# Two operations of a two-layer recurrent block move from VectorE to ScalarE: the state save of a scan and the last step of a layer norm

### Which function is being tuned?

```python
deltaA = jnp.exp(delta[..., None, None] * A[None, None])
deltaB_u = delta[..., None, None] * B_sel[:, :, None, :] * u[..., None]
def step(h, inp):
    a_t, bu_t, c_t = inp
    h = a_t * h + bu_t
    y_t = jnp.einsum('bdn,bn->bd', h, c_t)
    return (h, y_t)
...
h = jnp.einsum('btd,hd->bth', x, absmean(W_fc))
h = jax.nn.gelu(h, approximate=False)
h = layernorm(h, ln_w, ln_b)          # (h - mu) * rsqrt(var + eps) * w + b
return jnp.einsum('bth,dh->btd', h, absmean(W_proj))
```

### Which lines change?

The copy of the scan's last column into the state tile, and the scaling by weight and bias that ends the normalisation of a hidden block, are given to ScalarE. Their waits and their places in the program's order stay as they were.

```diff
-                        t_sv = p.op("vector", lambda e, j=j, i=i, n=n:
-                                    e.tensor_copy(st[i][:, n:n + 1],
-                                                  ht[j][:, 511:512]),
+                        t_sv = p.op("scalar", lambda e, j=j, i=i, n=n:
+                                    e.copy(st[i][:, n:n + 1],
+                                           ht[j][:, 511:512]),
                                     waits=[t_h])
                         state_tok[(c, i, n)] = t_sv
                         sv_guard[j] = t_sv
...
-                    t3 = p.op("vector", lambda e, m=m, j=j: e.tensor_scalar(
-                        hnb[j][:, :], hta[j][:, :], lnw[:, m:m + 1],
-                        lnb[:, m:m + 1], ALU.mult, ALU.add),
+                    t3 = p.op("scalar", lambda e, m=m, j=j: e.activation(
+                        hnb[j][:, :], hta[j][:, :], AF.Identity,
+                        scale=lnw[:, m:m + 1], bias=lnb[:, m:m + 1]),
                         waits=[t2, tok_ln, hn_store[j]])
```

### What does the profiler show before the change?

The page is one execution under the profiler, slowest core; times in us unless marked ns, Lnnn a source line. Parts: engine busy times, 40 slices in busy tenths (PEclk is TensorE's granted clock), DMA queues, the critical chain, the costliest instruction groups (busy, mean ns, idle before and its releaser), DMA issues.

```text
span 18009.4 us, 119812 instructions; the slowest of 8 cores (17926.6 to 18009.4 us)
## 1 busy us (share of the span) xinstructions
PE 10224.0 (57%) x39884; PEld 3789.6 (21%) x39884; DVE 5037.2 (28%) x7592; ACT 4806.5 (27%) x6001; POOL 112.5 (1%) x215
## 2 busy tenths in 40 slices
PE   0036777777304987979879789641333323333367
PEld 0012111111001433434334334210100001000023
DVE  0001000000122010010100100013988888888810
ACT  0012777777400011110111111111332223222300
POOL 0000000000010000000000000000000000000000
PEclk9987888888656998989999899865555555555587
DMA  9963000000123343433434334321011100111032
GB/s 117 117 121 88 8 9 8 8 11 8 53 90 120 137 140 124 154 124 132 147 124 156 124 123 153 111 75 60 19 35 35 35 30 23 36 35 35 21 111 85
DMA packets 698333, 1415.04 MB, mean 79 GB/s; under 512 B 264738, under 2 KB 387747, under 8 KB 627892
## 3 DMA queue, kind: packets, MB, share of 16 engines
q1 hardware_dynamic: 670612, 1216.52, 21.1%
q0 software_dynamic: 27120, 190.85, 6.7%
HBM read 1278.52 MB, written 292.18 MB: 87 GB/s over the span
## 4 chain that ended last, share of the span: by engine, by line
PE 46%; DVE 22%; SPq 10%; DMA 9%; issue 8%; ACT 4%; DVEq 1%; POOL 0%; ACTq 0%; POOLq 0%
PE pl L1029 10%; PE pl L1003 10%; SPq L125 8%; DVE s_ht L1480 7%; DVE s_bu L1474 4%; PE pl L723 4%; DVE s_cht L1495 3%; PE pl L697 3%; PE pl L1063 3%; PE pl L960 3%; PE pl L969 2%; PE pl L729 2%; DMA tz_b<-wfcm 2%; DMA tz_b<-wprojT 2%; SPq L123 2%
## 5 line engine op out<-in xcount | busy, mean ns | idle before, releaser
L711 ACT ACTIVATE c_at<-pl,c_cpool 128x1024 f16<-128x1024 f32 x2048 | 2086.1, 1192 | 629.4 <-PE pl L703 627.1
L1003 PE MATMUL pl<-d_hin,d_whb 128*128 128x512 bf16 x8192 | 1769.4, 379 | 8.9 <-DVE d_hin L987 8.9
L1029 PE MATMUL pl<-d_hmid,d_whb 128*128 128x512 bf16 x8192 | 1769.4, 379 | 8.3 <-ACT d_hmid L1015 8.3
L1084 DVE TENSOR_TENSOR d_g<-pl,d_w3sbc 128x512 f32<-128x512 f32 x64 | 39.0, 681 | 4434.5 <-PE pl L1063 4434.5
L1538 PE MATMUL pl<-f_hh,c_onescol 128*1 128x512 bf16 x256 | 129.0, 504 | 1985.5 <-ACT f_hh L1531 1985.5
L1480 DVE TENSOR_TENSOR_SCAN s_ht<-s_at,s_st,s_bu 128x512 f32<-128x512 f32 x896 | 1150.1, 1284 | 97.1 <-DVE s_bu L1474 4.1
L1469 ACT ACTIVATE s_at<-s_dl,s_A 128x512 f32<-128x512 f32 x1024 | 704.5, 717 | 1607.0 <-DVE s_ht L1480 1604.5
L697 PE MATMUL pl<-c_q,c_k 64*128 64x512 bf16 x2048 | 847.7, 426 | 389.7 <-DMA c_q<-q_scr 389.7
L1003 PEld LDWEIGHTS pl<-d_hin,d_whb 128*128 128x128 bf16 x8192 | 801.0, 98 | 977.3 <-issue 12.7
L1029 PEld LDWEIGHTS pl<-d_hmid,d_whb 128*128 128x128 bf16 x8192 | 801.0, 98 | 976.7 <-issue 12.0
L723 PE MATMUL pl<-c_at,c_v 128*65 128x512 f16 x2048 | 833.2, 407 | 219.0 <-ACT c_at L711 99.1
(11 more groups left out here) (188 smaller groups left out, 9514.7 us busy)
## 6 DMA issues: line engine op xcount, KB each, us to landing
d_whb<-h1m SPq DMA_DIRECT2D x256, 1024.0 KB, 5.5
d_whb<-h2m SPq DMA_DIRECT2D x256, 1024.0 KB, 5.5
d_w1b<-w1m SPq DMA_DIRECT2D x256, 256.0 KB, 2.7
d_w2b<-w2m SPq DMA_DIRECT2D x256, 256.0 KB, 2.7
d_w<-w3T SPq DMA_DIRECT2D x256, 256.0 KB, 3.6
f_wfb<-wfc16m SPq DMA_DIRECT2D x256, 256.0 KB, 2.6
h1m<-h1m POOLq DMA_DIRECT2D x4, 8192.0 KB, 571.6
h2m<-h2m POOLq DMA_DIRECT2D x4, 8192.0 KB, 887.7
```

The source lines that it names most:

```text
L711: e.activation(attAB[tb % NAP][:, :], self.pl[r][:, :], AF.Exp, scale=self.cp(2)),
L1003: r = e.matmul(self.pb[bank][:, :], whb[jb][:, kb * 128:(kb + 1) * 128], hin[kb][:, :], start=(kb == 0), stop=(kb == HB - 1))
L1029: r = e.matmul(self.pb[bank][:, :], whb[jb][:, kb * 128:(kb + 1) * 128], hmid[kb][:, :], start=(kb == 0), stop=(kb == HB - 1))
```

### How fast was the old version?

| what | us |
|---|---|
| median of 3 measured executions (lowest, highest) | 18277.38 (18187.39, 18584.31) |
| the profiled execution, its slowest core, by the clock of the times | 18010.9 |
| span of the profile, same core | 18009.4 |

### What did the forecast say?

VectorE was taken to set the pace in phase F. From 18277 us, adding 1240 us of stalls and subtracting 72 us (copy) and 180 us (normalisation) gave about 19265 us, range 19060 to 19530 us.

### What happened to the run time?

The change made the kernel slower: 19171.91 us against 18261.42 us for the kernel before (medians of 10 executions each, run side by side). That is 910 us.

A forecast was written before the change was run, and what follows sets the result against it.

The forecast's parts named there:

- the mechanism: Phase F, ScalarE: each copy, ahead of the next Exp, waits for its scan, ending ScalarE's lead; VectorE stalls, 1240 us.
- the stall: Phase F, after each state's last block: VectorE stalls about 9.7 us, 128 times, 1240 us.
- the savings: Phase F, VectorE's path: 72 us from the state copy and 180 us from the normalisation step.
- That VectorE sets the pace, and ScalarE runs ahead and waits for buffers: Phase F: VectorE's operations follow with hardly a gap; ScalarE runs up to eight Exps ahead, hiding two Gelu blocks per state.
- That the new order costs nothing within a state: Between scans VectorE has about 2.25 us of other work; a copy and a 0.72 us Exp fit in on ScalarE.
- 11.95 us: Between two scans at a state's end: 11.0 us table load to broadcast's end, 0.25 us copy, 0.7 us input product.
- The term that failed: Last part of the 11.0 us from table load to end of TensorE's B-row broadcast, read from one instance.
- The normalisation: 0.7 us a block: Normalisation ending phase F's chunks: a step falls from 2.12 to 1.4 us without its third operation, 256 times, 180 us saved.
- The copy: 0.07 us a block: Phase F, VectorE: the state copy delays the next product by 0.07 us, 1024 times, 72 us saved.
- The strongest way to the other side: Phase F: Gelu blocks still overlap VectorE's work, only savings remain, about 18025 us; faster by over 2% got 0.01.

### Why was the prediction right, and which term was off?

**The main cause.** The copy of each scan's last column waits for the newest scan, and it was put ahead of the next Exp in ScalarE's order. ScalarE lost its lead of up to eight Exps, and the two Gelu blocks that follow each state in ScalarE's order, which had run while VectorE still scanned that state, fell into a gap of VectorE. That gap costs 8.80 us at each of 120 changes of state and 8.2 us at each of 8 ends of a chunk: 1121 us. It is shown by order alone: with the same copies on the same engine, each eight blocks later in ScalarE's order, phase F took 4422 us instead of 5480 us, and one block later it took 5042 us.

**The forecast.** 19265 us was predicted, in a range of 19060 to 19530 us, and 19172 us were measured, 910 us above the kernel before. The direction and the mechanism were right. The sum had 988 us of loss; phase F grew by 912 us. Two errors offset each other in part: the stall was put 119 us too large, and the savings 43 us too large (252 us, where 209 us were measured).

**That VectorE sets the pace, and ScalarE runs ahead and waits for buffers, held.** Both halves save time where nothing else comes in. With the normalisation step alone on ScalarE phase F took 4401 us for 4568 us. With both operations on ScalarE, each copy eight blocks later in its order and no wait instruction added on VectorE, it took 4352 us. The Trainium skill, in "Perfetto Trace Analysis", section "Optimizing Scalar/DVE Operations", says that offloading work to ScalarE may make sense when VectorE is saturated. Here that is true of the work and was undone by its place in the order: the same two operations on ScalarE gave 4352 us in one order and 5480 us in the other.

**That the new order costs nothing within a state held.** Between two scans VectorE has other work for 2.3 us (3.575 - 1.284). A copy and an Exp on ScalarE fit in: ScalarE still sat idle for 2.76 us before most copies, and a block fell from 3.63 to 3.575 us. The Trainium skill, "PSUM — Partial Sum Buffer", section "Engine vs sequencer instructions", calls the queues of ScalarE and VectorE strictly first in, first out. This trace agrees: every one of the 1024 copies of the state held up what stood behind it on ScalarE, 2722.6 us in sum.

**The stall was sized 11% too large: 9.7 us, 128 times, 1240 us; it was 1121 us.** The prediction added up the way from the scan of a state's last block to the next scan: 11.95 us, against 2.25 us in the kernel before. On average it was 11.14 us, against 2.35 us (the 2.25 us had been read from the start of the copy, 0.1 us behind the scan's end). The term that failed is the way from the end of the second Square, ScalarE's last step for the two Gelu blocks, to the end of TensorE's broadcast of the next B row. In the one instance that was read, in the kernel before, it was 2.73 us, from the end of this Square to 15534.75 us:

```profile
15531.39 0.63 ACT L1535 ACTIVATE f_hsq<-f_hh 128x512 bf16<-128x512 bf16 x1
```

In the kernel after it is 1.67 us on average. All other pieces of the 11.95 us were within about 0.1 us; among them the copy, put at 0.25 us with no row to show it: 0.30 us pass from the scan's end to the table load. The term goes with TensorE's clock. Three stretches, in the view of windows (window, its length, busy us and number of instructions by engine, granted clock, DMA share, GB/s); first two of the kernel before, the first of them the one that was read:

```profile
15531.40:15535.00 3.60, 3.42 (x5) 1.32 (x6) 3.29 (x6) 3.57 (x5) 0.00 (x0) 0.50 0.26 73
15501.80:15504.00 2.20, 1.84 (x5) 0.80 (x6) 1.99 (x4) 2.17 (x3) 0.00 (x0) 1.00 0.40 119
```

The same view of the kernel after:

```profile
16028.80:16031.20 2.40, 1.99 (x5) 0.82 (x6) 0.08 (x1) 2.36 (x3) 0.00 (x0) 0.98 0.37 109
```

At a granted clock of 0.50 (1.2 GHz) the broadcast's two passes take 2.07 us, at 1.00 (2.4 GHz) 1.12 us. In the kernel before 32 of 128 broadcasts took 2.07 us and 67 took 1.12 us; in the kernel after 13 and 107 did (core 1 in both). The same matmul group and sums stand ahead of the broadcast in both kernels; why the clock is up more often in the second was not tried. The instance that was read was one of the slowest. The mean of the 128 before, 1.44 us, would have given a stall of about 9.1 us.

**The normalisation: 0.7 us a block was expected, 256 times, 180 us; 162 us came of it.** An undisturbed block does take 1.40 us instead of 2.12 us. But on average over the 248 steps from block to block inside the chunks it was 1.46 us instead of 2.13 us, which saves 166 us, and the last step of each chunk, which now runs on ScalarE after VectorE is done, ends 0.4 us later behind VectorE's last operation than before, 3 us in all. ScalarE waited for the stores that hold its two buffers, and VectorE at times for ScalarE (view of waits of the kernel after: who <- whom: us in total, times, longest):

```profile
ACT f_hnb L1615 <- DMA hn_scr<-f_hnb: 142.2, 198, 2.5
...
DVE f_hta L1609 <- ACT f_hnb L1615: 10.9, 23, 1.7
```

**The copy: 0.07 us a block was expected, and 0.05 us was measured** (3.627 to 3.575 us, 896 steps, 46.6 us). The product by C behind the copy took 0.688 us instead of 0.679 us on average, which is 0.01 us of the difference; the rest is open.

**The strongest way to the other side**, that the Gelu blocks would still overlap and only the savings remain, at 18025 us, did not come about. It needs the copies later in ScalarE's order. With each copy eight blocks later, and no wait added on VectorE, phase F was 216 us shorter than before, where 252 us of savings had been counted.

### What carries over to other kernels?

When an operation moves to an engine with idle time, ask what it waits for and what stands behind it there. An instruction that waits for the newest result of the pacing engine takes away the lead of everything behind it, however short it is: 0.19 us of copy cost 8.80 us of standstill at each change of state. Put it behind an instruction that has to wait for the same result anyway, here the Exp that reuses the scan's buffer; look whether this puts one more wait in front of the pacing engine; and read the price of a stall from several instances of the trace and not from one.

### What was not expected of the hardware?

One more wait instruction ahead of an operation on VectorE cost more than the small copy that had been taken off it. With the copies eight blocks late, a scan with three waits started 0.86 us after the input product, and with two waits 0.78 us. That is 0.07 us a block and 70 us in phase F (4422 against 4352 us), with the same work on every engine; with the copy left on VectorE phase F took 4401 us. It is the place of the wait that costs, by the trace's records of the wait instructions themselves, which the views leave out. With three waits, 960 of the 1024 scans on each core have two of them between the end of the input product and the scan, one on VectorE's own semaphore and 0.069 us later one on ScalarE's; with two waits, as in the kernel before, every scan has only the first there. The other wait on ScalarE is taken while VectorE still works on the addition ahead of the product (in both of these kernels in 99% of the blocks), where it holds nothing up. Three waits with the wait for the input product last were not run. The Trainium skill, "Perfetto Trace Analysis", section "Identifying Dependency Chains", notes that instructions that wait on several engines may get extra semaphore instructions ahead of them; here the program writes them itself, and this trace shows two of them ahead of a scan.

A change of the activation table takes 1.28 us in the trace and hardly anything beside it. From the timeline of ScalarE, kernel after:

```profile
16028.81 0.63 ACT L1535 ACTIVATE f_hsq<-f_hh 128x512 bf16<-128x512 bf16 x1
16029.46 1.28 ACT L1469 ACT_TABLE_LOAD   x1
16030.76 0.72 ACT L1469 ACTIVATE s_at<-s_dl,s_A 128x512 f32<-128x512 f32 x1
```

From the end of the Square to the start of the Exp, with the load between them, 1.31 us pass, at all 120 such places of each core. The Trainium skill, "ScalarE: Activation LUTs", section "What ACT_TABLE_LOAD costs", gives 1283 ns for the load, which agrees, and some 1380 ns of drain besides; the drain is not seen here.
